# Eight slots per step, blank matmuls at the start, and a gathered bias in a two-layer attention and mixture-of-experts kernel

## The edit

A step has eight slots in place of four, the two pairs of scores stand at slots 0 and 6, the weighing moves from slot 1 of 4 to slot 7 of 8, and the formulas of `plan()` give way to a table with one (step, slot) for every piece of work. TensorE first runs 11 matmuls of 512 columns on a zeroed tile. The matmul that added b2 goes, with what prepared its operand; in its place GpSimd gathers the row of b2 of each token's expert by two indirect DMAs per sequence and adds it to h, and the first expert's sum starts from that.

```diff
-TURN_SLOT = 1
-WEIGH_SLOT = 1
+SLOTS = 8
+BLANKS = 11
+TURN_SLOT = 2
+WEIGH_SLOT = 7
+EVAC_SLOT = 0
+PAIR_SLOTS = (0, 6)
...
+PLACES = {
...
+    "b2_add": {
+        (0,): (23, 0), (1,): (31, 0), (2,): (34, 4), (3,): (38, 7),
+    },
+    "b2_gather": {
+        (0,): (22, 6), (1,): (30, 5), (2,): (33, 4), (3,): (37, 4),
+    },
...
+    "router": {
+        (0,): (22, 2), (1,): (30, 2), (2,): (34, 1), (3,): (38, 2),
+    },
...
+}
 def plan():
...
-    for n, (a, b) in enumerate(SEQ):
-        start = G * n
...
+    for piece, places in PLACES.items():
+        for which, at in sorted(places.items(), key=lambda place: (place[1], place[0])):
+            when.setdefault(piece, {}).setdefault(at, []).append(which)
     return when
...
+            def gather_b2(b):
+                pool.wait_ge(route, b * ROUTER_STEPS + TT + 5)
+                if b:
+                    pool.wait_ge(h_b2_done, b)
+                for t in range(TT):
+                    pool.indirect_dma_start(b2_sel[:, t, :], None, b2, bass.IndirectOffsetOnAxis(
+                        ap=expert[:, t:t + 1], axis=0)).then_inc(b2_in, 16)
+            def add_b2(b):
+                pool.wait_ge(b2_in, 16 * TT * (b + 1))
+                if b:
+                    pool.wait_ge(acc_done, (b - 1) * 8 + 2)
+                pool.tensor_tensor(h_b2[:], h[:], b2_sel[:], ALU.add).then_inc(h_b2_done, 1)
...
+            dve.memset(blank[:], 0.0).then_inc(blank_done, 1)
             dve.wait_ge(consts, 1)
...
                 if e == 0:
                     dve.wait_ge(route, (b + 1) * ROUTER_STEPS)
+                    dve.wait_ge(h_b2_done, b + 1)
...
-                base = h if e == 0 else acc
+                base = h_b2 if e == 0 else acc
...
-                    pe.matmul(to[:, 0:TT * D], ones_r[:],
-                              b2_rows[:, e, :].rearrange("r (o d) -> r o d", o=1).to_broadcast([2, TT, D]),
-                              start=True, stop=False, skip_group_check=True)
...
+            def run_blank(count):
+                for _ in range(count):
+                    pe.matmul(HEADS[:], blank[:, 0:P], blank[:], start=True, stop=True, skip_group_check=True)
+
+            pe.wait_ge(blank_done, 1)
+            run_blank(BLANKS)
             pe.wait_ge(dve_idents, 1)
             for s in range(-1, LAST_STEP):
...
-                for slot in range(4):
-                    if slot % 2 == 0 and s >= 0:
-                        scores(s, PAIRS[slot // 2])
+                for slot in range(SLOTS):
+                    if slot in PAIR_SLOTS and s >= 0:
+                        scores(s, PAIRS[PAIR_SLOTS.index(slot)])
```

More of the change, by code:

```diff
@@ L70 @@
 SECOND = [G * SEQ.index((1, b)) for b in range(B)]
-TURN_SLOT = 1
-WEIGH_SLOT = 1
+SLOTS = 8
[3 more added lines that the diff above has]
+EVAC_SLOT = 0
 PAIRS = ((0, 1), (2, 3))
+PAIR_SLOTS = (0, 6)
 def key_major_head(slot):
     return (slot + 2) % HG
+PLACES = {
+    "att_t": {
+        (0,): (20, 2), (1,): (28, 5), (2,): (32, 3), (3,): (36, 4),
+    },
+    "b1": {
+        (): (15, 6),
+    },
[4 more added lines that the diff above has]
+        (0,): (22, 6), (1,): (30, 5), (2,): (33, 4), (3,): (37, 4),
+    },
+    "back": {
[3 rows of a table added]
+    },
+    "expert_sum": {
[3 rows of a table added]
+    },
+    "experts": {
[6 rows of a table added]
+    },
+    "h": {
+        (0,): (21, 7), (1,): (29, 7), (2,): (34, 1), (3,): (37, 7),
+    },
+    "h_t": {
+        (0,): (22, 3), (1,): (30, 4), (2,): (34, 3), (3,): (38, 2),
+    },
+    "keys_high": {
+        (2,): (3, 4), (3,): (9, 7), (4,): (11, 3), (5,): (13, 7), (6,): (17, 5), (7,): (25, 7),
+    },
+    "keys_low": {
+        (2,): (3, 4), (3,): (10, 6), (4,): (12, 4), (5,): (15, 6), (6,): (18, 6), (7,): (27, 0),
+    },
+    "norm1": {
+        (2,): (3, 3), (3,): (10, 1),
+    },
+    "norm1_stats": {
+        (2,): (1, 2), (3,): (7, 4),
+    },
+    "out_project": {
+        (0, 0): (21, 1), (0, 1): (21, 3), (1, 0): (28, 7), (1, 1): (29, 1), (2, 0): (33, 1), (2, 1): (33, 5),
+        (3, 0): (37, 0), (3, 1): (37, 4),
+    },
+    "place_values": {
+        (2,): (4, 4), (3,): (10, 4), (4,): (13, 2), (5,): (15, 2), (6,): (19, 4), (7,): (26, 6),
+    },
+    "project": {
+        (0, 0): (9, 3), (0, 1): (9, 5), (1, 0): (13, 3), (1, 1): (13, 5), (2, 0): (17, 5), (2, 1): (17, 5),
+        (3, 0): (25, 1), (3, 1): (25, 4),
+    },
+    "queries_high": {
+        (2,): (3, 7), (3,): (10, 5), (4,): (11, 7), (5,): (14, 3), (6,): (18, 5), (7,): (27, 2),
+    },
+    "queries_low": {
+        (2,): (5, 3), (3,): (11, 5), (4,): (13, 0), (5,): (14, 7), (6,): (20, 2), (7,): (27, 4),
+    },
+    "router": {
+        (0,): (22, 2), (1,): (30, 2), (2,): (34, 1), (3,): (38, 2),
+    },
+    "scale": {
[3 rows of a table added]
+    },
+    "source": {
+        (0,): (8, 1), (1,): (12, 4), (2,): (16, 6), (3,): (24, 4),
+    },
+    "source_bias": {
+        (0,): (10, 1), (1,): (12, 6), (2,): (18, 1), (3,): (25, 7),
+    },
+    "src_t": {
+        (0,): (9, 1), (1,): (13, 1), (2,): (17, 0), (3,): (24, 6),
+    },
+    "stacks": {
[6 rows of a table added]
+    },
+    "w1_high": {
+        (0,): (15, 7), (1,): (17, 1), (2,): (17, 5), (3,): (19, 1),
+    },
+    "w1_low": {
+        (0,): (15, 5), (1,): (17, 4), (2,): (17, 5), (3,): (19, 1),
+    },
+}
@@ L84, in plan @@
 def plan():
     when = {}
-    def due(piece, step, slot, *which):
-        when.setdefault(piece, {}).setdefault((step + slot // 4, slot % 4), []).append(which)
-    for n, (a, b) in enumerate(SEQ):
-        start = G * n
[L95 to L155, removed]
+    for piece, places in PLACES.items():
+        for which, at in sorted(places.items(), key=lambda place: (place[1], place[0])):
+            when.setdefault(piece, {}).setdefault(at, []).append(which)
     return when
@@ L163, in due @@
 def due(piece, step, slot):
-    return PLAN[piece].get((step, slot), [])
+    return PLAN.get(piece, {}).get((step, slot), [])
 def number(uses):
@@ L174, in act_uses @@
     for s in range(-1, LAST_STEP):
[L175 to L183, removed]
+        for slot in range(SLOTS):
+            if slot in PAIR_SLOTS and 0 <= s - 2 < JOBS:
+                yield from (("scores", s - 2, j) for j in PAIRS[PAIR_SLOTS.index(slot)])
+            for piece in ("stacks", "src_t", "att_t", "h_t", "b1"):
+                yield from ((piece, *which) for which in due(piece, s, slot))
+            if slot == TURN_SLOT and 0 <= s - 1 < JOBS:
+                yield ("maxima", s - 1)
+            yield from (("up", b, q) for b, q in due("experts", s, slot) if q < 2 * NE)
 def dve_uses():
     for s in range(LAST_STEP):
[L189 to L194, removed]
+        for slot in range(SLOTS):
+            if slot in PAIR_SLOTS and s < JOBS:
+                yield from (("scores", s, j) for j in PAIRS[PAIR_SLOTS.index(slot)])
+            for piece in ("back", "project", "out_project"):
+                yield from ((piece, *which) for which in due(piece, s, slot))
 FIRST_JOBS = [j for j in range(JOBS) if SEQ[j // G][0] == 0]
@@ L246, in build @@
         b1_cols = sb("b1_cols", [P, NE * FC])
-        b2_twice = sb("b2_twice", [2, NE * D])
+        b2_sel = sb("b2_sel", [P, TT, D])
+        h_b2 = sb("h_b2", [P, TT, D])
         ident = sb("ident", [P, P])
@@ L251, in build @@
         ident_r = sb("ident_r", [P, P], F32R)
+        blank = sb("blank", [P, 512], BF16)
         mask = sb("mask", [P, 2, P], BF16)
         half = sb("half", [P, TT])
[L254 to L258, removed]
         w1_high = sb("w1_high", [P, NE, FF], F32R)
@@ L313, in build @@
         consts = sem("consts")
+        blank_done = sem("blank_done")
         pads_done = sem("pads_done")
@@ L317, in build @@
         zeroed = sem("zeroed")
-        b2_step = sem("b2_step")
+        b2_in = sem("b2_in")
+        h_b2_done = sem("h_b2_done")
         act_bank_full, act_bank_read = sem("act_bank_full"), sem("act_bank_read")
@@ L351, in build @@
         outr = out.rearrange("b (t p) d -> b p t d", p=P)
-        WEIGHTS_IN, EXPERT_WEIGHTS_IN = 16 * 14, 16 * 4
+        WEIGHTS_IN, EXPERT_WEIGHTS_IN = 16 * 14, 16 * 3
         ROUTER_STEPS = TT + 5 + NE
@@ L400, in _ @@
             sp.dma_start(b1_rows[:], b1.rearrange("e (c p) -> (e c) p", p=P)).then_inc(expert_weights_in, 16)
-            sp.dma_start(b2_twice[:], b2.rearrange("e d -> (e d)").rearrange("(a n) -> a n", a=1)
-                         .to_broadcast([2, NE * D])).then_inc(expert_weights_in, 16)
             sp.dma_start(w1[:], W1.rearrange("e d f -> d e f")).then_inc(expert_weights_in, 16)
@@ L413, in _ @@
             pool.memset(half[:], -0.5).then_inc(zeroed, 1)
-            pool.memset(ones_2[:], 1.0).then_inc(zeroed, 1)
-            pool.wait_ge(zeroed, 3)
+            pool.wait_ge(zeroed, 1)
             pool.affine_select(out=ident[:], in_=ident[:], compare_op=ALU.not_equal, fill=1.0, base=0,
@@ L469, in _ @@
             pool.memset(mask[:], 0.0).then_inc(zeroed, 1)
```

(57 more changed lines are left out.)

## The computation

```python
x = x + _L0_xattn_ref(_layernorm(x), ctx_1024, ctx_1024)     # window: |i - j| <= 128
src = _layernorm(x)
attn = softmax(q k^T * 8**-0.5) v  @ Wo + bo                 # q, k, v = src @ W + b
h = _layer_norm(src + attn, ln1_g, ln1_b)
expert_idx = floor(h @ router_w + router_b) mod 4
for e in range(4):
    y = relu(h @ W1[e] + b1[e]) @ W2[e] + b2[e]
    ff_out += where(expert_idx == e, y, 0)
x = x + _layer_norm(h + ff_out, ln2_g, ln2_b)
```

## Where the time went without the edit

| what | value |
|---|---|
| median of 3 runs | 243.93 us (243.07 to 245.59) |
| the profiled execution: its time, its span | 244.24 us, 242.5 us |
| TensorE matmuls | 213.2 us busy, 88% |
| ScalarE, VectorE, GpSimd | 149.9, 146.7, 73.4 us busy |
| chain that ended last | PE 65%, ACT 14%, issue 9%, DVE 9% |

### Its profile

One profiled execution on the slowest core, in us unless ns is written; L12 is line 12 of the kernel. 1 busy time (PEld: TensorE's weight loads), 2 busy tenths in 40 slices (PEclk: granted clock), 3 DMA queues, 4 the chain that ended last, 5 costly groups with the idle time before them and its releaser, 6 DMA issues.

```text
span 242.5 us, 5061 instructions
## 1 busy us (share of the span) xinstructions
PE 213.2 (88%) x1865; PEld 147.4 (61%) x1865; DVE 146.7 (61%) x407; ACT 149.9 (62%) x334; POOL 73.4 (30%) x190
## 2 busy tenths in 40 slices
PE   1698899978897697989988999899999999999990
PEld 1465454534564463556555656666777788999990
DVE  6498444697595849454697834463896172674324
ACT  4627664774996759394777636866666664536440
POOL 6506533375674506274341301100101010110101
PEclk9999999999999859785899979799999999999998
DMA  4397000000000000000000000000000000000000
GB/s 128 75 221 238 4 0 4 1 3 0 0 3 0 3 0 0 3 1 3 1 3 0 3 0 1 3 0 0 4 0 24 1 3 0 24 1 0 24 0 22
DMA packets 6396, 4.86 MB, mean 20 GB/s; under 512 B 594, under 2 KB 5346, under 8 KB 6372
## 3 DMA queue, kind: packets, MB, share of 16 engines
q1 hardware_dynamic: 5828, 4.27, 6.5%
q10 hardware_dynamic: 544, 0.26, 0.4%
HBM read 4.01 MB, written 0.52 MB: 19 GB/s over the span
## 4 chain that ended last, share of the span: by engine, by line
PE 65%; ACT 14%; issue 9%; DVE 9%; POOL 2%; POOLq 0%; DVEq 0%; ACTq 0%
PE HEADS L964 15%; PE dve_bank L900 9%; PE Y L1028 9%; ACT probs L783 8%; DVE maxima L581 4%; PE act_bank L911 4%; PE act_bank L880 4%; PE act_bank L1001 4%; PE dve_bank L987 3%; PE dve_bank L974 3%; PE act_bank L924 3%; PE act_bank L1002 3%; PE act_bank L1003 2%; PE dve_bank L889 2%; PE HEADS L1028 2%
## 5 line engine op out<-in xcount | busy, mean ns | idle before, releaser
L581 DVE TENSOR_REDUCE maxima<-dve_bank 128x2 f32<-128x512 f32 x104 | 67.6, 685 | 47.2 <-PE Y L900 25.3
L783 ACT ACTIVATE probs<-act_bank 128x512 f32<-128x512 f32 x128 | 69.6, 603 | 17.3 <-PE act_bank L924 16.0
L924 PE MATMUL act_bank<-q_max_rows,k_rows 26*128 26x256 f32 x256 | 44.4, 357 | 2.0 <-ACT probs L783 1.8
L900 PE MATMUL dve_bank<-k_rows,q_rows 24*128 24x256 f32 x208 | 43.3, 367 | 1.9 <-DVE maxima L581 1.2
L964 PE MATMUL HEADS<-probs,values 128*32 128x256 f32 x512 | 40.7, 442 | 2.0 <-POOL probs L454 1.5
L802 ACT ACTIVATE hid<-act_bank,b_cols 128x256 f32<-128x256 f32 x64 | 26.8, 470 | 21.5 <-PE act_bank L1003 21.2
L900 PEld LDWEIGHTS dve_bank<-k_rows,q_rows 24*128 24x128 f32 x208 | 26.1, 207 | 15.4 <-issue 8.7
L454 POOL TENSOR_SCALAR_AFFINE_SELECT probs<-probs 128x256 f32<-128x256 f32 x64 | 24.6, 409 | 27.3 <-ACT probs L783 27.2
L924 PEld LDWEIGHTS act_bank<-q_max_rows,k_rows 26*128 26x128 f32 x256 | 27.6, 205 | 6.0 <-ACT probs L783 3.8
L422 POOL TENSOR_TENSOR rstd<-var_eps,half 128x2 f32<-128x2 f32 x16 | 11.4, 711 | 62.5 <-DVE var_eps L526 62.4
L775 ACT CAST q_max_rows<-act_bank 128x256 fp32r<-128x256 f32 x32 | 11.9, 373 | 29.0 <-PE act_bank L911 28.9
(11 more groups left out here) (110 smaller groups left out, 337.9 us busy)
## 6 DMA issues: line engine op xcount, KB each, us to landing
w<-in_L_ffn_W SPq DMA_DIRECT2D x1, 1024.0 KB
cb<-in_ctx SPq DMA_DIRECT2D x4, 128.0 KB, 5.3
out<-x SPq DMA_DIRECT2D x4, 128.0 KB, 1.8
xb<-in_x ACTq DMA_DIRECT2D x2, 128.0 KB, 3.3
xb<-in_x SPq DMA_DIRECT2D x2, 128.0 KB, 7.5
g_b<-in_L_ffn_ln_g SPq DMA_DIRECT2D x2, 64.0 KB, 6.2
be_b<-in_L_ffn_ln_b SPq DMA_DIRECT2D x2, 64.0 KB, 6.2
wqkv<-in_L_ffn_Wq SPq DMA_DIRECT2D x1, 64.0 KB, 2.9
```

The lines of the kernel that those rows point to most:

```text
L581: dve.tensor_reduce(maxima[:, job % 2, :, j], tile[:].rearrange("p (t k) -> p t k", k=S), AX.X, ALU.max)\
L783: act.activation(probs[:, job % 2, key_major_head(j), :, :], tile[:].rearrange("p (k q) -> p k q", q=S), ACT.Exp, scale=SCALE2 if SEQ[job ...
L900: ins = pe.matmul(tile[:, qt * S:(qt + 1) * S], q_rows[n % 2][rows, g, qt * P:(qt + 1) * P], k_rows[n % 3][rows, g, :], start=SEQ[n][0] == ...
L924: ins = pe.matmul(tile[:, kb * S:(kb + 1) * S], k_rows[n % 3][rows, g, kb * P:(kb + 1) * P], q_max_rows[rows, job % 2, :], start=True, sto ...
```

## Timing with the edit

The kernel now needs 9.5% less time.

The changed kernel takes 221.31 us (median of 4 runs, 220.19 to 222.10) against 244.59 us before (4 runs, 243.07 to 245.59). The ratio is 0.905, with a 95% interval of 0.898 to 0.912: 9.5% faster. Ratios here compare only executions within 1.5% of the fastest of their kernel, medians and ranges hold all of them, and the kernel before ranged from 239.85 to 255.13 us beside the experiments, so the ratios are what to compare. The profiled span falls from 242.5 to 219.6 us.

The account below looks back on a forecast made before the run. TensorE was taken to bound the kernel, 213.2 of 242.5 us busy. The sum was 243.9 - 7.5 - 5 - 1.5 = 229.9 us, predicted as 230 us with a range of 221 to 239 us.

Parts of the forecast that it names:

- the opening: First scores near 10 us to about 39 us: blank matmuls bring TensorE's higher clock level before the scores, 7.5 us back.
- the b2 matmuls: Between up- and down-projection: sixteen matmuls stretch the way from 0.12 to 0.52 us, 6.4 us in all, 5 us counted.
- the new places: Pieces moved in the steps: TensorE idle 7 of 35 us between 50 and 85 us; not priceable from rows, 1.5 us gained.
- The way to the other side: Clock drops back around first scores, unready pieces delay TensorE in the middle: about 247 us; slower by over 1% 0.08.
- the 2.3 us a step: Opening: the lower clock level's cost per step, from weighing-to-weighing distance falling from 6.47 to 4.12 us.

## Looking back

### Why the prediction was right on the outcome and wrong on its causes

The forecast was 230 us, 221 to 239 us, and faster; 221.3 us lies at the very edge of that range. The terms behind it were 7.5 us for the opening, 5 us for the b2 matmuls and 1.5 us for the new places: 14 us, where 23.3 us were measured. Two of the three were mis-sized.

**The main cause: the place of the weighing.** The prediction said that the new places can't be priced from rows, and gave them 1.5 us. This is the term that failed most: one of these places, the weighing's, is the largest part. With the weighing moved to the end of the step in the old kernel, and nothing else, the ratio was 0.956 (0.917 to 0.995), 4.4% of the 9.5%, or about 11 us. With it put back in front of the second pair in the new kernel, the time was 249.1 us in place of 221.3, no faster than the old one. Weighing last and b2 matmuls away, in the old kernel, gave 0.907 (0.895 to 0.919) against 0.905 for the whole change. Where no other piece stood between, the old order issued a step's second pair of scores and the next step's first pair back to back, into PSUM banks that VectorE and ScalarE had not read: at full clock the first pair's eight matmuls took 1.4 to 2.2 us to the next piece. With the weighing's 1 us between the pairs they took 0.45 us, and with the weighing put back in the new kernel 1.37 us again. A rival is only in part excluded: put back there, the weighing also waited 5.6 us for GpSimd's masked probabilities, and how much of the loss that made is not parted. In the old kernel its listed waits are 1.8 us, and with the weighing moved later in the new kernel's step, but still in front of the second pair, no such wait was left and the time was 260.9 us. It could have been seen ahead of the result in the timeline of a single step, by the distance of two starts; the profile counts most of that time as busy.

**Part of it came through the clock, in the old kernel.** From the 13th to the 19th job the old kernel took 34.7 us with a clock column of 0.72; with the weighing last it took 27.7 us at 1.00. What the lower level costs is read from the opening of the old kernel: a weighing, the turn of the maxima and two pairs of scores took 4.98 us at the lower level (from the weighing's start at 28.81 us to the transposes at 33.79 us) and 3.33 us at the higher (40.95 to 44.28 us), so a third of the time at the lower level is lost.

```profile
33.79 1.56 PE L880 MATMUL act_bank<-ident_r,k_tok 128*128 128x128 f32 x8
...
44.28 0.50 PE L880 MATMUL act_bank<-ident_r,q_tok 128*128 128x128 f32 x4
```

An estimate from these steps: a mean of 0.72, where the lower level counts 0.50, means 2 x 0.28 x 34.7 = 19.4 us at the lower level, which costs 19.4 x (1 - 3.33 / 4.98) = 6.4 us, most of the 7.0 us between the two. From the 23rd to the 28th job the old kernel's 35.2 us at 0.90 became 28.6 us at 1.00, more than that rate of the clock explains (2.3 us). In the new kernel the two profiles show no such part: with the weighing put back the span was 240.1 us, 20.5 us more, at the same mean clock of 0.903. The Trainium skill, page "TensorE: Matmul & The Clock Gate", section "A second HAM failure mode: psum-queue depth-cycling", tells of a kernel that goes through its PSUM banks with short idle times between groups of matmuls, and whose clock swings between the two levels. The two traces of the old order and the weighing put last agree with it (0.72 and 1.00 in that stretch), but the changed kernel has such swings too, where the old one has none: from 50 to 80 us its clock column is 0.87, 0.84 and 0.61, against 1.00. That the waits make the clock fall was not tried by itself.

**The other step that failed: "if the blank matmuls bring the higher level before the scores begin, I estimate 7.5 us back".** The blanks did bring it, for a moment: four transposes at 8.20 us ran in 0.53 us, and without the blanks the same four, at 8.34 us, took 0.75 us. But between the blanks' end near 6 us and the first step's matmuls at 9.45 us TensorE had little more than twelve transposes to do, and from 10 to 30 us its clock column is 0.50. The new kernel without blanks took 223.4 us (219.9 to 225.2), a ratio of 0.915 (0.880 to 0.949) that doesn't part it from 0.905, and its weighings changed from 1.93 to 1.07 us at the same place as with the blanks. The way to the other side that the prediction named, a clock that drops back in the gaps before the scores, is what happened; only the rest of that story, a worse order in the middle, did not. The profiles do differ by 4.2 us at the 4th job (40.0 and 35.8 us), and the higher level came by 30 us and not near 39. But without the blanks that job ends at 35.5 us. In the old kernel with the weighing last, it ends at 38.5 us, with a weighing still slow at 37.28 us (1.81 us); with the b2 matmuls, far behind the opening, left out as well, it ends at 35.7 us, and the weighing at 30.41 us takes 1.07 us. So 1.5 of the 4.2 us come with the weighing's place, and the moment of the rise, which moves between kernels of the same opening (one execution each, on two chips), is worth about the rest; the runs don't show it to be an effect of the change. The price itself was too high too: the 2.3 us a step were the difference of 6.47 and 4.12 us, of which the first holds eight transposes and the second four; without them it is 4.98 and 3.33 us, 1.65 us a step.

**The b2 matmuls: near.** 5 us was forecast, from 0.40 us for each of sixteen, less a part that is lost where TensorE waits for others. Left out alone they gave a ratio of 0.985 (0.966 to 1.003), 3.8 us with an interval that just holds no difference; in the last stage, where eight of sixteen lie, the trace shows 25.4 us in place of 28.8 us, 0.42 us each, and the whole change 26.1 us. The gather in their place landed within 3.4 us; TensorE did not wait for it directly, and 0.84 us by way of a norm that stood behind it on GpSimd.

**So the range held the time by luck:** 7.5 us counted for the blanks that the runs don't show, and a place worth some 11 us alone counted, with all the other places, as 1.5 us; the two errors partly cancelled.

### What to carry to other kernels

Where one engine fills a few banks that others empty, put a long piece that needs none of these banks between two fills that want the same ones; here one constant was worth 4.4% alone, while a table of some 200 places, with the blanks and the gather, was worth nothing that could be measured beside it. Ask of a blank warm-up what real work follows it at once: here the clock column was 1.00 from 6.1 to 9.5 us, while TensorE was busy for 1.27 us, and 0.50 from then to 30 us, when the scores ran. And an engine that is "busy" 88% can still be waiting inside (eight matmuls took 2.17 us in place of 0.45 us, with 0.47 us shown as idle); read start to start over one step before saying that an order can't be priced.

### What the runs showed of the hardware that was not expected

- The same opening rises to the higher level at different times. In the kernel before, a weighing still took 1.94 us at 35.28 us and the next 1.07 us at 40.95 us; with the b2 matmuls left out, a change that acts only far behind the opening, a slow one stood at 23.75 us, a fast one at 29.41 us, a slow one again at 34.23 us, and the next fast one at 39.77 us. The 4th job's exponentials ended at 40.0 and 38.8 us. The Trainium skill, page "TensorE: Matmul & The Clock Gate", section "Part 1: The HAM clock gate", says that the number of matmuls at the low level changes from run to run of one kernel; these two traces, of one opening in two kernels, agree.
- A clock column of 1.00 doesn't mean the higher level in the opening: in the kernel before it is 1.00 from 20 to 40 us, though the weighings at 23.13, 28.81 and 35.28 us take 1.94 us each, while in the kernel after the same 1.94 us stands beside 0.50.
